# Two stacked adaptive FFN layers on one core: weights of tiles 8 to 15 fetched by row, gate batches of 4 and 12 tiles, VectorE's work in another order

## The chip, the cores and the metric

The kernel runs on one core of one Trainium2 chip. The metric is device microseconds (us) for one execution, the median of several runs. Before the change it is 159.57 us (3 runs, 159.55 to 159.61).

## The reference, cut to what matters

The input x has 64 samples of 32 rows and 512 columns, float32. Each sample has a session id (0 to 7) and a length. Two layers follow each other, and each adds its result to x. The session weights of a sample, `W_sess[id]`, are 32 rows of 64 numbers.

```
# layer 0: condition (what this change touches most), then a mixture of 4 low-rank experts
xm  = x * (row < length of the sample)
h   = gelu(einsum('bct,bch->bht', xm, W_sess[id]) + b_sess[id])
y   = (einsum('bht,hs->bst', h, W2) + b2) * (column < seq_len)
x   = x + sum_e softmax(top2(y @ Wr.T))[e] * (y @ A[e].T @ B[e].T)
# layer 1: a dense product plus a mixture of 8 experts, then an FFN whose weights are
# a base plus an inverse Fourier transform of masked coefficients
c   = x @ W.T + 2 * sum_e softmax(top2(x @ Wr1.T + 5 * onehot(id)))[e] * (x @ A1[e].T @ B1[e].T)
out = x + c @ W_base.T + b_base + 0.5 * c @ (update made from enc, coefs and masks)
```

## The kernel before, in words

The 64 samples make 16 tiles of 128 partitions (4 samples of 32 rows), and TensorE's work on them is written out by hand in this order.

**Head.** TensorE runs small products to be awake, gathers the session weights of tiles 0 and 1 and the biases.

**Front loop, 16 tiles.** For tile t TensorE does `layer_h(t)` (L849: three products, with x split into a high part xh and a low part xl), then `layer_y(t - 1)` (L867), then `layer_mid(t - 2)` (L881). ScalarE splits x (`split_x`, L341) and does the GELU (L378). VectorE makes xl (`split_x`, L508), masks y (`mask_y`, L532) and saves the router product (`save_mid`, L541). Each engine has one queue in program order, so "iteration t" of VectorE is `split_x(t + 2)`, the extra work of that t (L654 to L704), `mask_y(t - 1)` and `save_mid(t - 2)`.

**Gathers.** The session weights reach the tiles through TensorE: GpSimd writes 0/1 patterns (`select_half`, L273), TensorE multiplies `w_sess2` by them (`gather(k)`, L807, at the tiles of `GATHER_AT`, L176), and ScalarE spreads the result into `wg`, high and low part at once (`spread`, L358). Sets 3 and 4 are tiles 8 to 11 and 12 to 15.

**Beside the loop** run the weights of layer 1: `product_g` (L838) at tile 4, four `product_wb` (L895) at tiles 9 to 12, VectorE's `add_wb` (L525), the splits of W and W_base on ScalarE (`split_w`, `split_wb`, L367 to L376), their low parts on GpSimd (`low_part`, L281). `product_kept` (L829) at tile 0 makes the router's share of the masked bias; its result goes to memory and back into `mid` by SP's queue (L222 to L227), ahead of the loads of x for tiles 6 and later.

**Gates of layer 0.** VectorE ranks 4 experts for 8 tiles at a time (`EARLY`, L41; `rank_first`, `rank_second`, `gate0`, L583 to L610): the first batch in iterations 10 to 15, the second in the middle stage.

**Middle stage.** TensorE: `layer_y(15)`, `turn_gm(0)`, `layer_mid(14)`, then `product_m1(0)`, `layer_mid(15)`, and for d = 1 to 3 `deltas(0, d - 1)`, `product_m1(d)` (L905, L942), then `deltas(0, 3)`, `product_m2` (L921) and `turn_gm(1)`. `deltas(0, k)` waits for the VectorE step `add_delta(0, k - 1)` (L949, L632). VectorE's order here is L709 to L730, ScalarE's L454 to L463, GpSimd's L311 to L323.

**Output stage, 16 tiles.** `multiply`, `finish`, `turn_gh` (L994 to L1062), bound by TensorE.

What holds the four engines together is semaphores alone; a few waits are named in the steps:

```
for k in (3, 4):
    for j in range(2):
        pool.wait_ge(y_done, 2 * (k - 2) + j)
        select_half(k, j)
...
if t >= 2:
    pe.wait_ge(h_ready, 2 * (t - 1))
...
pe.wait_ge(x1_ready, NC * grp + k)
```

Of the kernel before, what the change touches and what calls it, by code (L numbers as in the profile page):

```python
# [8 lines left out]
def adaln_ffn(nc, x, x_t, ids, w_sess_in, b_sess, small_in, enc_in_, coef_in_, mask_in_, dft, w_in_, wbase_in_, ax_in_,  # L9
# [8 lines left out]
    P = 128  # L18
# [22 lines left out]
    EARLY = 2 * GT  # L41
# [6 lines left out]
    with ctx:  # L48
# [12 lines left out]
        widths = (C, 1, 1, 2, NB, NT, NC, E0, E1, 2, 2, 2, 2)  # L61
# [5 lines left out]
        seq_b, sess_tok = parts[4:6]  # L67
        t_col, rev0, lane1, pair, pair_low, enc_side, g_side = (a.bitcast(fp32) for a in parts[6:])
# [10 lines left out]
        wg = sb("wg", [P, NT, 2, 2, H], f32r)  # L79
        h_bias = sb("h_bias", [P, NB // 2])  # L80
# [39 lines left out]

        r0 = [sb(f"r0_{k}", [P, EARLY, E0]) for k in range(7)]
        s0 = [sb(f"s0_{k}", [P, EARLY]) for k in range(8)]
# [15 lines left out]

        more_in, first_saved = sem("more_in"), sem("first_saved")
# [36 lines left out]
        GATHER_AT = {0: 1, 2: 2, 6: 3, 8: 4}  # L176
# [6 lines left out]
        def _(sp):  # L183
# [78 lines left out]
        def _(pool):  # L262
# [67 lines left out]
        def _(act):  # L330
# [90 lines left out]
            for t in range(NT):  # L421
                gelu(t)
                if t == 0:
# [7 lines left out]
                if t == G_AT + 1:  # L431
# [7 lines left out]
                if t == 3:  # L439
                    act.wait_ge(ax_in, 16)  # L440
                    a.activation(mxh[:, :, 0:L1C], ax[:, :, :], ACT.Copy).then_inc(axh_ready, 1)
                if t == 5:
                    act.wait_ge(b0_in, 16)
                    a.activation(b0_h[:, :], b0_t[:, :], ACT.Copy, scale=SCALE0).then_inc(b0h_ready, 1)
                if t == 7:
                    act.wait_ge(b1_in, 16)
                    a.activation(b1_h[:, :, :], b1_t[:, :, :], ACT.Copy).then_inc(b1h_ready, 1)
# [4 lines left out]
                if t == 14:  # L452
                    tanh0(0)
            gmt_high(0)  # L454
            a.activation(table[:, 1:2], table[:, 0:1], ACT.Sigmoid).then_inc(table_used, 1)
            for k in range(NC):
                m1_high(k)
                x1_high(0, k)
                if k == 2:
                    tanh0(1)  # L460
            act.wait_ge(m2_done, 1)
# [22 lines left out]
        def _(dve):  # L484
# [39 lines left out]

            def add_wb(m):  # L525
# [40 lines left out]
            def first_equal(values, top_, eq, ranked):  # L566

                wide = [P, EARLY, E0]
                then0(v.tensor_reduce(top_[:, :], values, X, ALU.max))
                then0(v.tensor_tensor(eq[:, :, :], values, top_[:, :].unsqueeze(2).to_broadcast(wide), ALU.is_equal))  # L570
                then0(v.tensor_tensor(ranked[:, :, :], eq[:, :, :], rev0.unsqueeze(1).to_broadcast(wide), ALU.mult))

            def first_hot(ranked, best, hot):

                wide = [P, EARLY, E0]
                then0(v.tensor_reduce(best[:, :], ranked[:, :, :], X, ALU.max))
                then0(v.tensor_tensor(hot[:, :, :], ranked[:, :, :], best[:, :].unsqueeze(2).to_broadcast(wide), ALU.is_equal))

            def logits0(batch):

                return mid[:, batch * EARLY:(batch + 1) * EARLY, K0:NM]

            def rank_first(batch, part):  # L583

                if part == 0:
                    dve.wait_ge(mid_saved, EARLY * (batch + 1))
                    dve.wait_ge(first_saved, 1)
                    first_equal(logits0(batch), s0[0], r0[0], r0[1])
                else:
                    first_hot(r0[1], s0[1], r0[2])  # L590
                    then0(v.scalar_tensor_tensor(r0[3][:, :, :], r0[2][:, :, :], NEG, logits0(batch), ALU.mult, ALU.add))

            def rank_second(batch, part):

                if part == 0:
                    first_equal(r0[3][:, :, :], s0[2], r0[0], r0[1])
                else:
                    first_hot(r0[1], s0[3], r0[4])
                    v.tensor_tensor(s0[4][:, :], s0[2][:, :], s0[0][:, :], ALU.subtract).then_inc(gap0_ready, 1)

            def gate0(batch):

                wide = [P, EARLY, E0]
                dve.wait_ge(tanh0_ready, batch + 1)
                then0(v.tensor_scalar(s0[6][:, :], s0[5][:, :], 0.5, 0.5, ALU.mult, ALU.add))
                then0(v.tensor_scalar(s0[7][:, :], s0[5][:, :], -0.5, 0.5, ALU.mult, ALU.add))
                then0(v.tensor_tensor(r0[5][:, :, :], r0[2][:, :, :], s0[6][:, :].unsqueeze(2).to_broadcast(wide), ALU.mult))
                then0(v.tensor_tensor(r0[6][:, :, :], r0[4][:, :, :], s0[7][:, :].unsqueeze(2).to_broadcast(wide), ALU.mult))
                v.tensor_tensor(gates0[:, batch * EARLY:(batch + 1) * EARLY, :], r0[5][:, :, :], r0[6][:, :, :],
                                ALU.add).then_inc(gates0_ready, 1)  # L610
# [36 lines left out]
            spread_first()  # L647
            for k in range(NC):
                v.tensor_scalar(t_mask[:, k, :], seq_b, t_col[:, k:k + 1], None, ALU.is_gt).then_inc(prep, 1)
            split_x(1)  # L650
            for t in range(NT + 1):
                if t + 2 < NT:
                    split_x(t + 2)
                if t == 0:  # L654
# [3 lines left out]
                                    mask[:, :, :, :].rearrange("p e k r -> p (e k r)"), ALU.mult).then_inc(wsum_step, 1)  # L658
                if t == 1:
# [8 lines left out]
                if t == 3:  # L668
# [3 lines left out]
                    v.tensor_scalar(lang[:, :, :], lang[:, :, :], LANG_BIAS, None, ALU.mult).then_inc(lang_ready, 1)  # L672
                if t == G_AT + 1:
# [3 lines left out]
                if t == G_AT + 3:  # L677
                    dve.wait_ge(g_high, 1)
# [487 lines left out]
```

## Time and profile before

| | us |
|---|---|
| median of 3 runs | 159.57 |
| the profiled execution | 159.42 |
| its span, first to last instruction | 157.1 |
| TensorE busy in the span | 150.2 (96%) |
| VectorE | 113.7 (72%) |
| ScalarE | 68.9 (44%) |
| GpSimd | 48.5 (31%) |
| DMA, mean rate | 115 GB/s |

A row of a timeline gives start, length, engine, line, operation, output and inputs, how many instructions are merged, and in brackets how long the engine sat idle before it and for whom. Engines are PE (TensorE), PEld (its weight loads), DVE (VectorE), ACT (ScalarE), POOL (GpSimd) and SPq (SyncE's DMA queue). Times are us from the start of the span. TensorE's granted clock is full in every slice.

### The profile page before, as it was taken

How to read it: one execution, taken by the hardware profiler on the slowest of the kernel's cores; microseconds unless marked ns; L12 is line 12 of the kernel's file. 1: busy time of each engine (PE TensorE's matmuls, PEld its weight loads, DVE VectorE, ACT ScalarE, POOL GpSimd, SP SyncE). 2: the span in 40 equal slices, each digit the busy share in tenths (PEclk: the TensorE clock that was granted, in tenths of full speed). 3: DMA queues.
4: the chain of work that ended last, by engine and by line, in shares of the span. 5: the costliest groups of instructions: out<-in, count | busy, mean ns of one | idle time of the engine just before them, and what ended most of it. 6: DMA issues, size and time to landing. Idle time of an engine off the chain costs nothing.

```text
span 157.1 us, 3967 instructions
## 1 busy us (share of the span) xinstructions
PE 150.2 (96%) x1552; PEld 132.3 (84%) x1552; DVE 113.7 (72%) x319; ACT 68.9 (44%) x154; POOL 48.5 (31%) x50
## 2 busy tenths in 40 slices
PE   6979999999999699999999999999999999999992
PEld 6958787887777587888999899999999898999991
DVE  2797747799999764866757767777867686765663
ACT  0879778997898451344222230222032211211120
POOL 1440522032679570334236302333233113300000
PEclk9999999999999999999999999999999999999999
DMA  4976999795004300000430114511101110112105
GB/s 126 330 253 172 292 308 391 270 381 161 4 4 113 159 0 4 0 0 0 136 131 6 67 67 123 215 67 67 67 0 71 67 69 2 67 67 71 67 0 200
DMA packets 8513, 18.03 MB, mean 115 GB/s; under 512 B 1320, under 2 KB 2096, under 8 KB 7984
## 3 DMA queue, kind: packets, MB, share of 16 engines
q1 hardware_dynamic: 7616, 16.85, 31.3%
q10 hardware_dynamic: 880, 0.94, 1.7%
q8 instruction: 12, 0.20, 0.5%
q14 instruction: 5, 0.04, 0.1%
HBM read 13.58 MB, written 4.21 MB: 113 GB/s over the span
## 4 chain that ended last, share of the span: by engine, by line
PE 81%; DVE 12%; issue 5%; POOL 0%; DVEq 0%; POOLq 0%
PE bank L1032 36%; PE bank L1002 8%; PE bank L917 7%; PE bank L877 5%; PE bank L951 5%; PE bank L862 5%; PE bank L890 3%; DVE xl L513 3%; PE bank L956 3%; PE bank L824 2%; PE bank L927 2%; DVE wbase L530 2%; DVE mid L549 1%; PE bank L845 1%; PE bank L938 1%
## 5 line engine op out<-in xcount | busy, mean ns | idle before, releaser
L467 ACT ACTIVATE g<-top 128x1 f32<-128x1 f32 x16 | 4.7, 294 | 56.0 <-DVE top L750 56.0
L384 ACT ACTIVATE hact<-bank,h_bias 128x512 f32<-128x512 f32 x32 | 20.2, 685 | 6.1 <-PE bank L862 5.8
L1032 PE MATMUL bank<-mxh,x1h 128*128 128x392 f32 (+1 forms) x64 | 20.7, 323 | 0.0
L1032 PE MATMUL bank<-mxh,wb_h 128*128 128x392 f32 (+1 forms) x64 | 20.6, 322 | 0.0
L877 PEld LDWEIGHTS bank<-small,hact 128*64 128x64 f32 x512 | 16.2, 138 | 4.6 <-issue 4.0
L1032 PE MATMUL bank<-mxh,x1l 128*128 128x392 f32 (+1 forms) x64 | 20.0, 312 | 0.0
L1032 PE MATMUL bank<-mxl,wb_h 128*128 128x392 f32 (+1 forms) x64 | 19.9, 312 | 0.0
L1032 PE MATMUL bank<-mxh,wb_l 128*128 128x392 f32 (+1 forms) x64 | 19.9, 311 | 0.0
L1032 PE MATMUL bank<-mxl,x1h 128*128 128x392 f32 (+1 forms) x64 | 19.8, 310 | 0.0
L300 POOL TENSOR_TENSOR wb_l<-w_nat,wb_h 128x512 fp32r<-128x512 f32 x8 | 10.3, 1290 | 29.0 <-ACT wb_h L401 29.0
L300 POOL TENSOR_TENSOR x1l<-xt,x1h 128x512 fp32r<-128x512 f32 x8 | 10.3, 1288 | 26.4 <-ACT x1h L401 26.4
L877 PE MATMUL bank<-small,hact 128*64 128x64 f32 x512 | 18.4, 225 | 0.0
L1002 PE MATMUL bank<-m2h,wg 128*128 128x256 f32 x64 | 14.8, 296 | 0.1
L537 DVE TENSOR_TENSOR ysum<-bank,t_mask 128x512 f32<-128x512 f32 x16 | 11.0, 688 | 4.4 <-PE bank L877 4.2
L513 DVE TENSOR_TENSOR xl<-xn,xh 128x512 fp32r<-128x512 f32 x16 | 11.5, 725 | 2.3 <-ACT xh L346 2.3
L1002 PEld LDWEIGHTS bank<-m2h,wg 128*128 128x128 f32 x64 | 10.8, 188 | 2.8 <-DVE wg L777 2.4
L743 DVE TENSOR_TENSOR wbase<-bank,bias_b 128x256 f32<-128x256 f32 x32 | 12.0, 417 | 1.0 <-PE bank L1002 0.9
L1032 PEld LDWEIGHTS bank<-mxl,x1h 128*128 128x128 f32 x64 | 12.1, 188 | 0.4
L1032 PEld LDWEIGHTS bank<-mxh,x1h 128*128 128x128 f32 x64 | 12.0, 188 | 0.4
L1032 PEld LDWEIGHTS bank<-mxh,wb_h 128*128 128x128 f32 x64 | 12.1, 188 | 0.2
L1032 PEld LDWEIGHTS bank<-mxl,wb_h 128*128 128x128 f32 x64 | 12.1, 188 | 0.2
L777 DVE TENSOR_TENSOR wg<-bank,wg 128x128 fp32r<-128x128 f32 x16 | 4.7, 291 | 10.3 <-ACT wg L476 10.3
(133 smaller groups left out, 337.5 us busy)
## 6 DMA issues: line engine op xcount, KB each, us to landing
xn<-in_x SPq DMA_DIRECT2D x15, 256.0 KB, 4.7
out<-wbase SPq DMA_DIRECT2D x15, 256.0 KB, 2.0
xt<-in_x_t SPq DMA_DIRECT2D x2, 1024.0 KB, 5.3
w_nat<-in_x_t SPq DMA_DIRECT2D x2, 1024.0 KB, 5.1
wbase<-in_W_base SPq DMA_DIRECT2D x4, 256.0 KB, 6.2
w_nat<-in_W SPq DMA_DIRECT2D x4, 256.0 KB, 5.5
mid<-kept_rows SPq DMA_DIRECT2D x4, 136.0 KB, 3.6
xt<-in_dft SPq DMA_DIRECT2D x1, 512.0 KB, 5.5
```

The costliest lines, as they stand in the source:

```text
L300: g.tensor_tensor(x1l[grp % 2][:, k, :], xt[grp % 2][:, k, :], x1h[grp % 2][:, k, :].bitcast(fp32), ALU.subtract).then_inc(x1l_ready, 1)
L384: a.activation(hact[:, t % 3, j, :], bank_a[t % 2][j][:, :], ACT.Gelu, bias=h_bias[:, 2 * t + j:2 * t + j + 1]).then_inc(h_ready, 1)
L513: v.tensor_tensor(xl[:, t % 4, :], xn[:, t % 4, :], xh[:, t % 4, :].bitcast(fp32), ALU.subtract).then_inc(xl_ready, 1)
L537: v.tensor_tensor(ysum[:, t % 3, :, :, :], bank_y[t % 2][:, :].rearrange("p (k b c) -> p k b c", k=NC, b=QB), t_mask[:, :, t * QB:(t + 1) ...
L743: v.tensor_tensor(o_sb[:, u % 3, cols], src, bias_b[:, cols], ALU.add).then_inc((half_saved, out_saved)[h], 1)
L862: last = mm(bank_a[t % 2][j][:, :], wg[rows, t, part, :, :].rearrange("p b h -> p (b h)"), src[rows, t % 4, :], start=(step == 0), stop=(s ...
L877: last = mm(bank_y[t % 2][half * HP:(half + 1) * HP, k * P + j * 2 * C:k * P + (j + 1) * 2 * C], hact[:, t % 3, j, k * P + half * HP:k * P ...
L890: last = mm(bank_mid[half * HP:(half + 1) * HP, 0:NM], ysum[:, t % 3, k, half * QH:(half + 1) * QH, :].rearrange("p b c -> p (b c)"), rout ...
L917: last = mm(bank_m1[d % 2][:, :], a[:, k, at], b[:, k, :], start=(k == 0 and part == 0), stop=(k == NC - 1 and part == 2))
L951: last = mm(bank_x[:, :], b[:, k * P:(k + 1) * P], gmt[:, :], start=(part == 0), stop=(part == 1))
L1002: last = mm(dst, lhs[u % 3], rhs[:, cols], start=False, stop=False, skip_group_check=True)
L1032: last = mm(slots[t % 3][h][:, 0:(NX0, NX1)[h]], lhs[grp % 2][:, k, n * P:(n + 1) * P], rhs[:, k, half_x[h]], start=(k == 0 and part == 0) ...
```

## The change

The session weights of tiles 8 to 15 no longer go through TensorE. VectorE works out, for each partition and tile, the row of a table in memory (`find_rows`; a row of zeros stands at the end for masked rows); GpSimd issues 8 indirect transfers, each of 128 rows of 256 bytes; ScalarE spreads the rows into the high part, and VectorE makes the low part. With that, sets 3 and 4 lose their selects on GpSimd and their gathers on TensorE. The gate batches become tiles 0 to 3 and tiles 4 to 15. Several steps of VectorE, ScalarE and GpSimd, and two of SP and TensorE, stand elsewhere.

```
-    EARLY = 2 * GT
+    BATCHES = ((0, GT), (GT, NT))
...
-        GATHER_AT = {0: 1, 2: 2, 6: 3, 8: 4}
+        GATHER_AT = {0: 1, 2: 2}
+        ROWS_AT = {5: 3, 8: 4}
...
             sp.dma_start(dft_sb, dft).then_inc(dft_in, 16)
+            load_x(5)
             sp.wait_ge(kept_saved, 1)
             sp.dma_start(kept_rows.rearrange("b t n -> t b n"), kept[:, :]).then_inc(kept_out, 16)
-            load_x(5)
...
-            for k in (3, 4):
-                for j in range(2):
-                    pool.wait_ge(y_done, 2 * (k - 2) + j)
-                    select_half(k, j)
-            low_part(b1_l[:, :, :], b1_t[:, :, :], b1_h[:, :, :], (b1h_ready, 1), b1l_ready)
+            pool.wait_ge(row_ready, 1)
+            for k, (first, end) in enumerate(SETS[3:]):
+                for t in range(first, end):
+                    g.indirect_dma_start(w_raw[:, t - FROM, :], None, w_rows, bass.IndirectOffsetOnAxis(row_id[:, t:t + 1], 0)).then_inc(rows_in[k], 16)
...
-            for k in range(2, NC):
-                low_part(wb_l[:, k, :], wbase[:, k, :], wb_h[:, k, :], (wbh_ready, k + 1), wbl_ready)
+            low_part(wb_l[:, 2, :], wbase[:, 2, :], wb_h[:, 2, :], (wbh_ready, 3), wbl_ready)
             gate_l0(0)
+            low_part(wb_l[:, 3, :], wbase[:, 3, :], wb_h[:, 3, :], (wbh_ready, 4), wbl_ready)
+            low_part(b1_l[:, :, :], b1_t[:, :, :], b1_h[:, :, :], (b1h_ready, 1), b1l_ready)
+            x1_low(0, 0)
             low_part(mxl[:, :, 0:L1C], ax[:, :, :], mxh[:, :, 0:L1C], (axh_ready, 1), axl_ready)
+            x1_low(0, 1)
+            x1_low(0, 2)
             gate_l0(1)
-            for k in range(NC):
-                x1_low(0, k)
+            x1_low(0, 3)
...
+            def spread_rows(k):
+                first, end = SETS[k]
+                act.wait_ge(rows_in[k - 3], 16 * (end - first))
+                for b in range(2):
+                    a.activation(wg[:, first:end, 0, b, :], w_raw[:, first - FROM:end - FROM, :], ACT.Copy,
+                                 scale=pair[:, b:b + 1]).then_inc(spread_ready, 1)
...
+            def find_rows():
+                dve.wait_ge(more_in, 16)
+                v.tensor_scalar(row_f[:, :], sess_tok, float(C), in_quad, ALU.mult, ALU.add).then_inc(row_step, 1)
+                v.tensor_scalar(row_ok[:, :], lens_tok, in_quad, None, ALU.is_gt).then_inc(row_step, 1)
+                dve.wait_ge(row_step, 2)
+                v.scalar_tensor_tensor(row_f[:, :], row_f[:, :], float(-S * C), row_ok[:, :], ALU.add, ALU.mult).then_inc(row_step, 1)
+                dve.wait_ge(row_step, 3)
+                v.tensor_scalar(row_id[:, :], row_f[:, :], float(S * C), None, ALU.add).then_inc(row_ready, 1)
+
+            def spread_rows_low(k):
+                first, end = SETS[k]
+                dve.wait_ge(spread_ready, 2 * k)
+                for b in range(2):
+                    v.scalar_tensor_tensor(wg[:, first:end, 1, b, :], w_raw[:, first - FROM:end - FROM, :], pair[:, b:b + 1],
+                                           wg[:, first:end, 0, b, :].bitcast(fp32), ALU.mult, ALU.subtract).then_inc(spread_low, 1)
...
             spread_first()
+            split_x(1)
             for k in range(NC):
                 v.tensor_scalar(t_mask[:, k, :], seq_b, t_col[:, k:k + 1], None, ALU.is_gt).then_inc(prep, 1)
-            split_x(1)
...
+                if t == 0:
+                    find_rows()
...
-                if t in (10, 11):
-                    rank_first(0, t - 10)
-                if t in (12, 13):
-                    rank_second(0, t - 12)
+                if t in (8, 9):
+                    rank_first(0, t - 8)
+                if t in (10, 11):
+                    rank_second(0, t - 10)
+                if t - 1 in ROWS_AT:
+                    spread_rows_low(ROWS_AT[t - 1])
...
             rank_first(1, 0)
             rank_first(1, 1)
+            rank_second(1, 0)
             plus_one(1)
-            rank_second(1, 0)
+            rank_second(1, 1)
             m1_low(1)
             add_delta(0, 1)
-            rank_second(1, 1)
             plus_one(2)
             m1_low(2)
+            gate0(1)
             add_delta(0, 2)
             plus_one(3)
             m1_low(3)
             add_delta(0, 3)
-            gate0(1)
...
-                if t == 0:
-                    product_kept()
                 if t >= 1:
                     layer_y(t - 1)
+                if t == 1:
+                    product_kept()
```

Not shown, but part of it: `layer_h(t)` from tile 8 on also waits for `spread_low`; VectorE's split of the encoder rows (L682 to L687, two instructions) goes from iteration 8 to iteration 4, ScalarE's copy ahead of it (L433) from tile 5 to tile 1; VectorE's two `b0_l` instructions (L696 to L702) go from iteration 9 to behind the loop, either side of `gmt_low(0)`; `gate0(0)` goes from iteration 15 to 14, `tanh0(0)` from 14 to 12. On ScalarE the copy of `kept` goes from tile 0 to tile 1, the splits of `b0`, `b1` and `ax` from tiles 5, 7 and 3 to behind the loop: `b0_h` ahead of `gmt_high(0)`, `b1_h` between `m1_high(0)` and `x1_high(0, 0)`, and the `ax` part of `mxh` behind `x1_high(0, 0)`; `tanh0(1)` goes ahead of `x1_high(0, 2)`.

## Rows read from the trace of the kernel before

**Rows 1.** Windows: length, then PE, PEld, DVE, ACT, POOL busy, clock, DMA, GB/s.

```profile
25.47:34.95 9.48, 9.48 (x183) 7.88 (x179) 7.95 (x15) 9.40 (x18) 2.09 (x2) 1.00 0.91 339
34.95:52.27 17.32, 16.08 (x317) 12.17 (x313) 16.88 (x36) 14.35 (x26) 11.00 (x8) 1.00 0.32 102
57.50:74.88 17.38, 17.38 (x93) 13.92 (x90) 11.85 (x32) 6.98 (x13) 5.32 (x6) 1.00 0.00 1
```

**Rows 2.** The chain that ended last, front: start, us, what.

```profile
8.98 0.99 issue
...
16.11 0.89 PE bank L862 x6
17.00 1.08 PE bank L877 x32
18.08 0.48 PE bank L890 x16
...
26.45 1.04 PE bank L824 x8
...
45.97 1.22 DVE r L571
```

**Rows 3.** Timeline of TensorE, 50 to 54 us.

```profile
52.27 0.70 PE L890 MATMUL bank<-small,ysum 128*64 128x68 f32 x16 [1.24 <-DVE mid L549]
```

**Rows 4.** Timeline of VectorE, 7 to 10 us.

```profile
7.22 2.64 DVE L649 TENSOR_SCALAR t_mask<-id_b 128x64 f32<-128x64 int32 x4
```

**Rows 5.** Timeline of SP's queue, 10 to 15 us.

```profile
10.91 0.63 SPq L223 DMA_DIRECT2D kept_rows<-kept  x1
...
14.56 0.94 SPq L188 DMA_DIRECT2D xn<-in_x  x1
```

**Rows 6.** Timeline of ScalarE, 18 to 20 us.

```profile
19.14 0.63 ACT L346 ACTIVATE xh<-xn 128x512 fp32r<-128x512 f32 x1 [0.85 <-DMA xn<-in_x]
```

**Rows 7.** Groups by line and form, first 100 us: count, then busy us, mean ns.

```profile
L363 ACT ACTIVATE wg<-bank,id_b 128x512 fp32r<-128x512 f32 x6 | 3.8, 688 | 0.0
...
L284 POOL TENSOR_TENSOR mxl<-ax,mxh 128x544 fp32r<-128x544 f32 x1 | 1.3, 1342 | 0.0
...
L681 DVE SCALAR_TENSOR_TENSOR mxl<-wsum,id_b,gm 128x512 fp32r<-128x512 f32 x1 | 0.8, 750 | 0.0
```

**Rows 8.** Timeline of VectorE and GpSimd, 32 to 52 us.

```profile
32.59 1.50 DVE L685 TENSOR_SCALAR gm<-mxl,id_b 128x512 f32<-128x512 f32 x1
...
48.85 0.67 DVE L530 TENSOR_TENSOR wbase<-wbase,bank 128x512 f32<-128x512 f32 x1
...
50.16 1.17 DVE L599 TENSOR_TENSOR s<-s,s 128x8 f32<-128x8 f32 x1
...
48.32 2.98 POOL L284 TENSOR_TENSOR wb_l<-wbase,wb_h 128x512 fp32r<-128x512 f32 x2
```

**Rows 9.** Timeline of ScalarE, 60 to 63 us.

```profile
60.94 0.60 ACT L406 ACTIVATE mxh<-bank 128x512 fp32r<-128x512 f32 x1 [1.85 <-DVE bank L616]
```

**Rows 10.** Timeline of VectorE and GpSimd, 62 to 68 us.

```profile
62.98 0.19 DVE L570 TENSOR_TENSOR r<-mid,s 128x32 f32<-128x32 f32 x1
...
63.65 1.27 DVE L577 TENSOR_TENSOR r<-r,s 128x32 f32<-128x32 f32 x1
...
65.19 0.30 DVE L616 TENSOR_TENSOR bank<-bank,ident 128x128 f32<-128x128 f32 x1
...
66.83 0.68 DVE L637 TENSOR_TENSOR xt<-xt,bank 128x512 f32<-128x512 f32 x1
...
63.59 1.29 POOL L300 TENSOR_TENSOR x1l<-xt,x1h 128x512 fp32r<-128x512 f32 x1 [5.31 <-ACT x1h L401]
```

**Rows 11.** The chain that ended last, middle stage: start, us, what.

```profile
65.12 2.81 PE bank L917 x12
67.93 0.47 PE bank L951 x2
...
74.88 2.13 PE bank L1032 x12
```

More of the change, by code:

```diff
@@ L66, in adaln_ffn @@
         delta, p_col, in_quad, quad_no = (a.bitcast(fp32) for a in parts[0:4])
-        seq_b, sess_tok = parts[4:6]
-        t_col, rev0, lane1, pair, pair_low, enc_side, g_side = (a.bitcast(fp32) for a in parts[6:])
+        seq_b, sess_tok, lens_tok = parts[4:7]
+        t_col, rev0, lane1, pair, pair_low, enc_side, g_side = (a.bitcast(fp32) for a in parts[7:])
         t_mask = sb("t_mask", [P, NC, NB])
@@ L119, in adaln_ffn @@
         mid_first = sb("mid_first", [P, LATE, NM])
-        r0 = [sb(f"r0_{k}", [P, EARLY, E0]) for k in range(7)]
-        s0 = [sb(f"s0_{k}", [P, EARLY]) for k in range(8)]
+        r0 = [sb(f"r0_{k}", [P, WIDEST, E0]) for k in range(7)]
+        s0 = [sb(f"s0_{k}", [P, WIDEST]) for k in range(8)]
         gates0 = sb("gates0", [P, NT, E0])
@@ L137, in adaln_ffn @@
         o_sb = wbase
+        row_step, row_ready, spread_low = sem("row_step"), sem("row_ready"), sem("spread_low")
+        rows_in = [sem(f"rows_in{k}") for k in range(len(SETS) - 3)]
         more_in, first_saved = sem("more_in"), sem("first_saved")
@@ L410, in tanh0 @@
                 act.wait_ge(gap0_ready, batch + 1)
-                a.activation(s0[5][:, :], s0[4][:, :], ACT.Tanh, scale=-0.5).then_inc(tanh0_ready, 1)
+                n = BATCHES[batch][1] - BATCHES[batch][0]
+                a.activation(s0[5][:, 0:n], s0[4][:, 0:n], ACT.Tanh, scale=-0.5).then_inc(tanh0_ready, 1)
             split_x(0)
@@ L438, in _ @@
                     spread(GATHER_AT[t])
[L439 to L447, printed above, removed]
+                if t in ROWS_AT:
+                    spread_rows(ROWS_AT[t])
                 if 9 <= t < 9 + NC:
@@ L451, in _ @@
                     split_wb(t - 11)
-                if t == 14:
+                if t == 12:
                     tanh0(0)
+            act.wait_ge(b0_in, 16)
+            a.activation(b0_h[:, :], b0_t[:, :], ACT.Copy, scale=SCALE0).then_inc(b0h_ready, 1)
             gmt_high(0)
@@ L457, in _ @@
                 m1_high(k)
-                x1_high(0, k)
+                if k == 0:
+                    act.wait_ge(b1_in, 16)
+                    a.activation(b1_h[:, :, :], b1_t[:, :, :], ACT.Copy).then_inc(b1h_ready, 1)
                 if k == 2:
                     tanh0(1)
+                x1_high(0, k)
+                if k == 0:
+                    act.wait_ge(ax_in, 16)
+                    a.activation(mxh[:, :, 0:L1C], ax[:, :, :], ACT.Copy).then_inc(axh_ready, 1)
             act.wait_ge(m2_done, 1)
@@ L597, in rank_second @@
                 else:
-                    first_hot(r0[1], s0[3], r0[4])
-                    v.tensor_tensor(s0[4][:, :], s0[2][:, :], s0[0][:, :], ALU.subtract).then_inc(gap0_ready, 1)
+                    first_hot(r0[1], s0[3], r0[4], n)
+                    v.tensor_tensor(s0[4][:, 0:n], s0[2][:, 0:n], s0[0][:, 0:n], ALU.subtract).then_inc(gap0_ready, 1)
             def gate0(batch):
-                wide = [P, EARLY, E0]
+                first, end = BATCHES[batch]
+                n = end - first
@@ L612, in plus_one @@
+                then0(v.tensor_tensor(r0[6][:, 0:n, :], r0[4][:, 0:n, :], s0[7][:, 0:n].unsqueeze(2).to_broadcast(wide), ALU.mult))
+                v.tensor_tensor(gates0[:, first:end, :], r0[5][:, 0:n, :], r0[6][:, 0:n, :], ALU.add).then_inc(gates0_ready, 1)
             def plus_one(d):
@@ L708, in _ @@
                     save_mid(t - 2)
+            dve.wait_ge(ident_ready, 1)
+            v.tensor_copy(b0_l[K0:P, :].rearrange("p (a n) -> p a n", n=HP),
+                          ident[HP:P, 0:HP].unsqueeze(1).to_broadcast([HP, D // HP, HP])).then_inc(b0l_ready, 1)
             gmt_low(0)
+            dve.wait_ge(b0h_ready, 1)
+            v.scalar_tensor_tensor(b0_l[0:K0, :], b0_t[0:K0, :], SCALE0, b0_h[0:K0, :].bitcast(fp32), ALU.mult,
+                                   ALU.subtract).then_inc(b0l_ready, 1)
             plus_one(0)
@@ L855, in layer_h @@
                 else:
-                    pe.wait_ge(spread_ready, 2 * [first <= t < end for first, end in SETS].index(True))
+                    k = [first <= t < end for first, end in SETS].index(True)
+                    pe.wait_ge(spread_ready, 2 * k)
+                    if k >= 3:
+                        pe.wait_ge(spread_low, 2 * (k - 2))
                 if t >= 2:
@@ L1110, in laid_out @@
     d = x.shape[2]
-    quads = ids.reshape(-1, 4).T.repeat(32, axis=0)
+    quads, quad_lens = (v.reshape(-1, 4).T.repeat(32, axis=0) for v in (ids, a["_lenS"]))
     rows = np.concatenate([ids, a["_lenS"]])
```

86 lines of the change are left out of this document (41 added, 45 removed).

## The prediction

> **What bounds the kernel now.** I read the busy shares first: TensorE is at 96%, so the time is TensorE's work plus the few places where it waits. The windows then show three stages. From 57.50 us on TensorE never pauses in the middle stage, and VectorE fills 11.85 us of 17.38 [rows 1]. In the front loop a plain tile costs TensorE 0.89 + 1.08 + 0.48 = 2.45 us, a gather of four tiles comes on top with 1.04 us [rows 2]. VectorE is nearly as full as TensorE from 34.95 to 52.27 us (16.88 of 17.32 us), and at its end TensorE stands for 1.24 us waiting for `save_mid` [rows 1, 3]. The chain of waits says what made VectorE late: among others a ranking step that lasts 1.22 us where such a step normally lasts 0.19 [rows 2, 10]. Clock is 1.00 in every stretch, so it is no term here. The kernel's time is therefore where TensorE starts its middle stage (57.50), plus the middle stage (to 74.88, [rows 11]), plus an output stage that the change leaves as it is.
>
> **Front: head.** TensorE waits 0.99 us before `product_kept` [rows 2], because `t_mask` is ready only at 7.22 + 2.64 = 9.86 us [rows 4]. With `split_x(1)` ahead of `t_mask` and `product_kept` one tile later, tile 1 starts behind the gather and the wait disappears; the product itself stays. I take 0.9 us. VectorE gets four small `find_rows` steps in iteration 0, some 0.2 us each (a small step is 0.19 [rows 10]), 0.9 us with their waits; they end near 12.3 us and are covered, as `mask_y(0)` is wanted only near 14.7 us. If that cover were gone, 0.9 us would be lost.
>
> **Front: x for tile 6.** The copy of `kept` now stands behind the second GELU on ScalarE, near 12.7 us instead of 10.91 [rows 5]. SP's queue waits for it with all later loads behind it, so x of tile 6, issued 14.56 - 10.91 = 3.65 us behind it, goes out near 16.35 us. It was wanted at the moment it landed, 19.14 us, 4.6 us after issue [rows 5, 6], so it will land near 20.95. The later x loads had more than that to spare, except tile 7. VectorE's iteration 4 ends near 24.4 us with the encoder steps in it, TensorE wants its result at 24.1: 0.3 us of the 0.9 are lost, 0.6 are left. `load_x(5)` ahead of the wait costs nothing, as tile 5's data then land earlier.
>
> **Front: gathers.** Two gathers of 1.04 us leave TensorE [rows 2]: 2.1 us, if nobody else sets the pace. Check: from 25.47 to 34.95 us VectorE works 7.95 us [rows 1]; the encoder pair leaves it (1.50 + 0.75, [rows 7, 8]) and one pair of `spread_rows_low` comes (half the elements of the 0.75 us step in [rows 7], so 2 x 0.38): 6.5 us, against 7.4 us for TensorE. ScalarE had 9.40 us; four 0.69 us spreads [rows 7] and three splits of 0.63 [rows 6] go, two 0.92 us spreads of rows come: near 6.6 us. From 34.95 to 52.27 VectorE had 16.88 us; `b0_l` goes (a full and a half step, 1.1 us by [rows 7]), the two blocked ranking steps (about 1.0 each beyond their 0.2 us) mostly go because ranking starts two iterations earlier, one `spread_rows_low` pair comes: 14.5 us against 16.1 for TensorE; ScalarE has 14.35. So TensorE sets the pace, with little room, and the 1.24 us wait [rows 3] goes too. Sum: 0.6 + 2.1 + 1.24 = 3.9 us; I take off 0.2 for tile 7's data and a busy ScalarE: **3.7 us**, middle stage from 53.8 us. The gate batch of 4 tiles has the same number of steps as one of 8, so it saves next to nothing.
>
> **Front: the indirect transfers.** No row shows one. Lower bound for GpSimd: nothing on the path, since it is idle between its selects and `w_l`. Upper bound: each holds GpSimd like the dearest full-tile work near it, 1.34 us [rows 7], 8 in a row, 10.7 us from 12.3 to 23.0 us; the first four would land well ahead of tile 8 (29.8 us). I take no cost, since the gap on GpSimd that they fill is longer than either. Their 1024 pieces share the queues with the x loads at a DMA share of 0.91 and more [rows 1]; that is inside my 0.2 us. The Trainium skill (DMA: Bandwidth & Descriptors, Anatomy of one DMA) gives about 2.0 us plus bytes at 436 GB/s for one transfer from GpSimd's queue, so by that page 32 KB would land 2.1 us after issue and the sum would be the same.
>
> **Middle stage.** Times here are on the clock of before. VectorE's 12-tile ranking follows `add_delta(0, 0)` at 62.8 us, now nine steps ahead of `plus_one(1)` instead of six. GpSimd used to have one `x1_low` in that stretch; now `b1_l`, `x1_low(0, 0)` and the `ax` part stand there back to back. `b1_h` can start only behind `m1_high(0)` (60.94 + 0.60, [rows 9]), so GpSimd is taken from 62.2 us for three times 1.3 us, to 66.2. What that does: a VectorE step with two SBUF inputs that starts while GpSimd runs is held to the end of GpSimd's step. The 0.2 us step at 63.65 lasted 1.27 us and ended with GpSimd's 63.59 + 1.29; the one at 50.16 ended with GpSimd's pair at 51.30 [rows 8, 10]. So: the first comparison starts at 63.0 and ends at 63.7; the product behind it is held to 65.1, the next comparison to 66.5; the last four steps are free. `plus_one(1)` comes at 67.45, not 65.19, and `add_delta(0, 1)` ends at 69.75, not 67.51 [rows 10]. `deltas(0, 2)` needed it at 67.93 [rows 11]: TensorE stands 1.85 us. `gate0(1)`, five steps and 1.0 us, now stands ahead of `add_delta(0, 2)`, which then ends at 73.5; TensorE, ready at 73.05, loses 0.5 more. The rest is covered: `gate_l0(1)` ends with `product_m2`, and `x1_low(0, 3)` near 78.2 is wanted at 78.8. `b0_h` and `b0_l` (0.6 and 1.1 us) are hidden behind the last `layer_mid` steps and `product_m1(0)`, which runs 2.8 us. **Loss 2.35 us.** Its bounds are 0.3 (no step is held) and 3.4 us (a hold in `gate0(1)` as well).
>
> **Sum.** 157.1 - 3.7 + 2.35 = 155.75 us of span; the profiled execution had 159.42 - 157.1 = 2.32 us around its span: 158.07. It stood 0.15 us under the median, so **158.2 us**.
>
> **Rule against row.** The rows say that a held step waits for GpSimd's whole step. The Trainium skill (SBUF: State Buffer, Who interferes with whom) limits this to VectorE steps with two SBUF inputs, or in a two-port mode, against a GpSimd step that reads SBUF; the trace agrees, as `add_wb`, with an input in PSUM, took 0.67 us beside GpSimd's pair [rows 8]. By that page a transfer prepared on GpSimd can be starved by VectorE's two-port steps too; the sum would still be the same, as the rows are early.
>
> **Rivals.**
> - *The holds don't line up* (GpSimd's three steps lie otherwise): nine steps of 0.22 us end at 64.8, ahead of 65.19; the middle stage loses 0.35 at most. 159.57 - 3.7 + 0.35 = 156.2 us. For it: one hold of before disappears. Against: all holds in the trace follow the rule. Chance 0.22.
> - *VectorE, ScalarE or late x data keep the pace*: the gathers' 2.1 us are gained only by a third. Front gain 2.3, 159.6 us. For it: ScalarE is within 1 us of TensorE everywhere; tile 7's load has under 1 us to spare. Chance 0.15.
> - *Slower: issuing an indirect transfer holds VectorE.* It reads its row numbers in SBUF. Between 12.3 and 22.6 us VectorE has eight steps with two SBUF inputs; held by back-to-back GpSimd steps of 1.3 us [rows 7], each waits half of one, 0.65 us,, 5.2 us, of which 2.7 are slack. 158.2 + 2.5 = 160.7 us. It decides once a transfer holds longer than about 0.5 us. Chance 0.20.
> - *The rows come too late*, and TensorE waits at tile 8 or 12: past 160 us. GpSimd would have to take over 2 us each. Chance 0.03.
>
> **Numbers.** The forecast has 0.40; its own range is 157.2 to 159.2. A measurement of this kernel tells 0.2%, 0.3 us, from no change. Faster holds the forecast and the first rival, 0.62; same takes most of the second, 0.13; slower is 0.25. The range that leaves 2 in 10 out is 156.0 to 160.7.
>
> **What would show it.** Right: `deltas(0, 0)`'s stage starts near 53.8 us; no gap for `save_mid` at the loop's end; two or three held ranking steps of 0.6 to 1.4 us behind `add_delta(0, 0)`, and TensorE idle some 1.9 us before `deltas(0, 2)`. Wrong: a middle stage of under 18 us, long `xl` steps between 12 and 23 us, or ScalarE idle for x at tile 7 or later.

## The result, and the profile after

The changed kernel takes 158.34 us (median of 19 runs, 157.06 to 159.43), the kernel before 159.53 us in the same calls (19 runs, 159.40 to 159.94): ratio 0.9917, 95% interval 0.99 to 0.9933. It is faster by 1.2 us, and its runs spread over 2.4 us where those of before spread over 0.5. The profiled execution took 158.50 us, its span is 156.2 us, 0.9 less than before. Ratios leave out the runs that lie more than 1.5% above the fastest of their kernel: one of these 19, one of the kernel with both middle-stage edits below, and three (160.68 to 160.92 us) of the kernel with 9 pairs of first products, whose other nine have a median of 158.55 us.

The time is where the middle stage starts plus how long it lasts. The chain that ended last shows both (start, us, what): the first row is the start of the middle stage, 57.57 on the chain of before; the last is the start of the output stage, 74.88 before [rows 11].

```profile
54.84 3.00 PE bank L961 x12
...
70.20 0.73 PE bank L995 x2
70.93 2.79 PE bank L971 x12
...
74.16 2.18 PE bank L1076 x12
```

The front gained 57.57 - 54.84 = 2.73 us. The middle stage lasts 19.32 us where it lasted 17.31, which gives back 2.0. TensorE's waits in the changed kernel (total us, times, longest): the one for `mid` at the loop's end [rows 3] is gone, the one before `product_kept` too, and a new one of 1.4 us for `add_delta(0, 1)` (L678) is there.

```profile
PE bank L1000 <- POOL ident L274: 1.6, 1, 1.6
PE bank L995 <- DVE xt L678: 1.4, 1, 1.4
PE bank L947 <- DVE wbase L567: 0.5, 1, 0.5
```

**Middle stage.** VectorE's timeline. The three long ranking steps are the ones to look at:

```profile
60.25 0.50 DVE L607 TENSOR_TENSOR r<-mid,s 128x48 f32<-128x48 f32 x1
...
61.26 0.95 DVE L614 TENSOR_TENSOR r<-r,s 128x48 f32<-128x48 f32 x1
62.24 1.28 DVE L630 SCALAR_TENSOR_TENSOR r<-r,mid 128x48 f32<-128x48 f32 x1
63.56 0.20 DVE L606 TENSOR_REDUCE s<-r 128x12 f32<-128x48 f32 x1
...
64.29 0.30 DVE L657 TENSOR_TENSOR bank<-bank,ident 128x128 f32<-128x128 f32 x1
```

And GpSimd's in the same stretch:

```profile
59.39 1.30 POOL L291 TENSOR_TENSOR b_l<-b_t,b_h 128x512 fp32r<-128x512 f32 x1 [6.54 <-ACT b_h L473]
60.85 1.30 POOL L307 TENSOR_TENSOR x1l<-xt,x1h 128x512 fp32r<-128x512 f32 x1 [0.17 <-ACT x1h L418]
62.10 1.36 POOL L291 TENSOR_TENSOR mxl<-ax,mxh 128x544 fp32r<-128x544 f32 x1
```

Each long step ends 0.06 us behind a step of GpSimd: 60.75 behind 60.69, 62.21 behind 62.15, 63.52 behind 63.46. Unheld, such a step takes 0.21 us, so the holds cost 0.29 + 0.74 + 1.07 = 2.1 us of VectorE. `plus_one(1)` (L657) starts at 64.29, which is 67.02 on the clock of before.

**Front loop.** The transfers, on GpSimd's timeline; there are eight, the last starts at 22.04:

```profile
12.80 1.30 POOL L317 DMA_INDIRECT w_raw<-in_W_rows,row_id  x1 [2.70 <-DVE row_id L552]
14.41 1.07 POOL L317 DMA_INDIRECT w_raw<-in_W_rows,row_id  x1 [0.30 <-issue]
15.79 0.94 POOL L317 DMA_INDIRECT w_raw<-in_W_rows,row_id  x1 [0.31 <-issue]
```

VectorE beside them, with steps of two SBUF inputs, and two `xl` steps of the second half of the loop:

```profile
13.98 0.68 DVE L532 TENSOR_TENSOR xl<-xn,xh 128x512 fp32r<-128x512 f32 x1
...
16.15 0.68 DVE L532 TENSOR_TENSOR xl<-xn,xh 128x512 fp32r<-128x512 f32 x1
...
42.52 1.62 DVE L532 TENSOR_TENSOR xl<-xn,xh 128x512 fp32r<-128x512 f32 x1
...
45.46 1.62 DVE L532 TENSOR_TENSOR xl<-xn,xh 128x512 fp32r<-128x512 f32 x1
```

Beside the transfers an `xl` step takes its usual 0.68 us. The two late ones, and two more (36.60, 1.25 us and 39.79, 0.93 us), each end 0.54 or 0.55 us behind a `w_l` step of GpSimd: 42.52 + 1.62 = 44.14 against the end of the row below, 43.60.

```profile
42.31 1.29 POOL L291 TENSOR_TENSOR select<-w_nat,select 128x512 fp32r<-128x512 f32 x1 [2.13 <-ACT select L388]
```

These holds came at places that the prediction did not look at. What they cost is best read from the starts of `layer_y(t)` on TensorE, the 16 rows of L922 with x32 (L877 before), where a plain tile takes 2.46 us and one with `product_wb` 2.88:

| start, us | y(0) | y(1) | y(5) | y(7) | y(8) | y(15) |
|---|---|---|---|---|---|---|
| before | 11.46 | 14.47 | 27.41 | 33.38 | 35.85 | 55.25 |
| changed | 10.71 | 14.21 | 26.12 | 31.04 | 33.53 | 52.52 |
| ahead | 0.75 | 0.26 | 1.29 | 2.34 | 2.32 | 2.73 |

The head brings 0.26 once `product_kept` has run in iteration 1, each dropped gather 1.03 to 1.05, and from y(8) on, where 1.24 us of wait disappear, only 0.41 are won: the changed kernel slips by 0.53 us from y(9) to y(10) and by 0.55 us from y(11) to y(12).

### The profile page after: what moved, and what is told of

The parts are those of the page before. It is cut to its first block, busy times and chain, and to the rows that moved or that the text cites. A ratio compares the mean times of both kernels' runs of the same rounds, so it can differ in the third digit from the quotient of the medians.

```text
span 156.2 us, 3948 instructions
## 1 busy us (share of the span) xinstructions
PE 149.3 (96%) x1536; PEld 131.1 (84%) x1536; DVE 113.8 (73%) x327; ACT 67.4 (43%) x154; POOL 51.9 (33%) x54
## 4 chain that ended last, share of the span: by engine, by line
PE 82%; DVE 12%; issue 2%; ACT 1%; POOL 0%; POOLq 0%; DVEq 0%
PE bank L1076 37%; PE bank L1046 8%; PE bank L922 8%; PE bank L907 7%; PE bank L995 4%; PE bank L935 4%; PE bank L1000 3%; DVE xl L532 3%; PE bank L961 2%; PE bank L971 2%; PE bank L866 1%; PE bank L887 1%; PE bank L982 1%; DVE xt L678 1%; DVE wbase L567 1%
## 5 line engine op out<-in xcount | busy, mean ns | idle before, releaser
L922 PEld LDWEIGHTS bank<-small,hact 128*64 128x64 f32 x512 | 16.2, 138 | 5.2 <-issue 3.6
L922 PE MATMUL bank<-small,hact 128*64 128x64 f32 x512 | 18.4, 225 | 0.0
L532 DVE TENSOR_TENSOR xl<-xn,xh 128x512 fp32r<-128x512 f32 x16 | 14.0, 877 | 4.0 <-ACT xh L355 4.0
```

The source lines that it names most:

```text
L532: v.tensor_tensor(xl[:, t % 4, :], xn[:, t % 4, :], xh[:, t % 4, :].bitcast(fp32), ALU.subtract).then_inc(xl_ready, 1)
L922: last = mm(bank_y[t % 2][half * HP:(half + 1) * HP, k * P + j * 2 * C:k * P + (j + 1) * 2 * C], hact[:, t % 3, j, k * P + half * HP:k * P ...
```

## Experiments

Every kernel was timed in five rounds beside the kernel before. The ratio is to that kernel.

**Middle stage: which steps of GpSimd, and which order.** First, the two low parts that are not urgent are taken out of the ranking's way:

```
+ ScalarE, behind the copy to b0_h: copy to b1_h, copy to mxh[ax]
- ScalarE, the same two, between m1_high(0) and m1_high(1)
  GpSimd:
- x1_low(0, 0)
  low_part(mxl[ax])
+ x1_low(0, 0)
```

> The splits of b1 and ax on ScalarE and GpSimd stand ahead of the middle stage, as an undo of that part of the change; VectorE's order stays. Theory (VectorE's ranking steps with two SBUF inputs are held by three GpSimd steps back to back): of the three held steps behind add_delta(0, 0) (0.50, 0.95, 1.28 us) at most one stays long, plus_one(1) comes 1 to 2 us earlier in its stage, TensorE's 1.4 us wait for add_delta in front of the third deltas product disappears or shrinks below 0.4 us, and the time falls by 1.0 to 1.5 us against the changed kernel, to about 157.1 us. Rival (the wait comes from VectorE's order: three more ranking steps ahead of plus_one(1) and the gate ahead of add_delta(0, 2)): the wait stays at 1 us or more and the time stays near 158.3 us.

157.78 us (156.81 to 158.27, 5 runs), ratio 0.9887 (0.9871 to 0.9902). The middle stage lasts 18.24 us instead of 19.32, the wait is 0.4 us instead of 1.4, and of the three held steps one is left (60.35, 1.23 us, behind `x1_low(0, 0)`). The mechanism is shown: holds go when GpSimd's steps go. The time fell by only 0.6 us where 1.0 to 1.5 were expected, and its interval overlaps that of the changed kernel, so it is the length of the stage that shows the gain.

Second, GpSimd is left alone and VectorE goes back to its old order:

```
+ plus_one(1)
  rank_second(1, 0)
- plus_one(1)
- rank_second(1, 1)
  m1_low(1); add_delta(0, 1)
+ rank_second(1, 1)
  plus_one(2); m1_low(2)
- gate0(1)
  add_delta(0, 2)
+ gate0(1)
```

> Only VectorE's order in the middle stage is undone: rank_second(1, 0) behind plus_one(1), rank_second(1, 1) behind add_delta(0, 1), the gate behind add_delta(0, 2). Theory (held steps): the holds are in rank_first, ahead of plus_one(1) in either order, so they stay; only the three free ranking steps (0.65 us) and the gate (1.0 us) leave the path. The wait for add_delta(0, 1) falls from 1.4 to about 0.8 us, the later one goes, and the time falls by 0.5 to 1.1 us, to about 157.5 us. Rival (order alone): no wait of over 0.2 us is left, the time falls by 1.9 us or more.

157.95 us (157.12 to 158.81, 6 runs), ratio 0.9901 (0.987 to 0.9931). The three steps are held as before (0.50, 0.94, 1.29 us), but three fewer steps stand ahead of `plus_one(1)`, and the middle stage lasts 18.79 us. Its wait for `add_delta(0, 1)` is 0.8 us, as expected, but a second one of 0.3 us is left; here too the time alone overlaps that of the changed kernel.

Both together:

> Both edits of the two runs above. Theory: the middle stage, 19.3 us in the changed kernel and 17.3 us before the change, comes back to 17.3 to 17.6 us with no wait of TensorE in it, and the time is about 156.4 us (1.9 us under the changed kernel). Rival (the stage lost its time elsewhere, in TensorE's own products): it stays over 18.3 us.

156.96 us (156.15 to 159.11, 6 runs), ratio 0.9821 (0.9801 to 0.9841), a middle stage of 17.7 us: 1.6 us of the 2.0 given back are there again, and the time falls by 1.4 us where 1.9 were expected. GpSimd's early steps now meet another step of VectorE: the first of `b0_l`, 0.42 us elsewhere, takes 1.21 us here and lies on the chain. Whether this is the missing 0.4 us was not tested.

**Head.** The four edits of the head are undone, all else is the changed kernel:

```
  VectorE: - split_x(1)   t_mask (4 steps)   + split_x(1)
  TensorE: product_kept() in iteration 0, ScalarE's copy of kept too
  SP:      - load_x(5)    wait and kept rows  + load_x(5)
```

> The head as before the change: split_x(1) behind t_mask, product_kept at tile 0, the copy of kept at tile 0, load_x(5) behind the kept rows; all else as changed. Theory (the new head took TensorE's 0.99 us wait away, but lays bare when the warm-up products end, which differs from run to run): the time is 0.2 to 0.9 us over the changed kernel's median, near 158.8 us, and the runs scatter less (changed kernel 157.06 to 159.43 us; before 159.40 to 159.94 us), within 1 us. Rival (the scatter comes from the x data or the indirect transfers): the scatter stays over 2 us.

157.76 us (157.64 to 157.77, 4 runs), ratio 0.9886 (0.9871 to 0.99). By the medians the old head is 0.6 us faster than the new one (the two intervals touch at 0.99), and the spread falls from 2.4 to 0.13 us. The spread was expected to fall, the time was expected to rise by 0.2 to 0.9 us, and that missed. The last experiment below makes the same undo with both middle-stage edits in, and there the intervals lie apart: 156.15 against 156.96 us, ratios 0.9769 to 0.9795 against 0.9801 to 0.9841. Why the spread falls, the first products show. TensorE's first row, of the changed kernel:

```profile
1.56 5.41 PE L1000 MATMUL bank<-ident 128*128 128x128 f32 x26 [1.56 <-POOL ident L274]
```

The same 26 products took 4.51 us in the profiled execution of before. The granted clock reads 1.00 in both; windows show 16 products up to 4.5 us before the change and 15 after it, then 11 between 4.5 and 5.5 us before and 6 after. Across the profiled executions of the kernels with 13 pairs they took 4.51 to 5.74 us, with no order by kernel. With the new head tile 0's `layer_y` follows them one to one: it starts at 9.91 us for 4.61 or 4.62, at 10.14 for 4.84, 10.48 for 5.17, 10.71 for 5.41 and 11.04 for 5.74. With the old head it starts at 11.46 for 4.51 to 4.63 and at 11.61 to 11.64 for 5.39 to 5.72, because the wait for `t_mask` takes the delay up. The two rows of that wait, with first products of 4.53 us (the kernel with the head undone)

```profile
9.97 0.66 PE L877 MATMUL bank<-small,t_mask 128*64 128x68 f32 x8 [0.96 <-issue]
```

and of 5.45 us (the encoder kernel without row transfers, below):

```profile
10.12 0.67 PE L834 MATMUL bank<-small,t_mask 128*64 128x68 f32 x8 [0.20 <-issue]
```

So the 0.99 us wait of before [rows 2] was a cushion. Taking it out gains at most 1.1 us when the products are quick and 0.1 when they are slow (`layer_y(1)` at 14.54 us for 5.74 with both middle-stage edits, at 14.66 for 5.72 in the encoder kernel below). Even when quick it is lost again by the loop's end: with 4.62 us the kernel with early low parts starts `layer_y(1)` 1.06 us ahead of this one (13.41 against 14.47) and `layer_y(15)` 0.21 us behind it (51.87 against 51.66). This kernel's `xl` steps all take 0.68 us between 12 and 44 us; those of the other are held, up to 1.63 us. What decides is which of the two engines starts first. This kernel:

```profile
36.16 0.68 DVE L532 TENSOR_TENSOR xl<-xn,xh 128x512 fp32r<-128x512 f32 x1
...
36.26 1.73 POOL L291 TENSOR_TENSOR select<-w_nat,select 128x512 fp32r<-128x512 f32 x1 [13.20 <-ACT select L388]
```

and the changed kernel:

```profile
36.60 1.25 DVE L532 TENSOR_TENSOR xl<-xn,xh 128x512 fp32r<-128x512 f32 x1
...
36.02 1.28 POOL L291 TENSOR_TENSOR select<-w_nat,select 128x512 fp32r<-128x512 f32 x1 [12.94 <-ACT select L388]
```

With the old head three of the `xl` steps start 0.06 to 0.17 us ahead of GpSimd's `w_l` step, and it is GpSimd's step that grows, to 1.66 to 1.77 us. In the changed kernel `w_l` starts 0.21 to 0.90 us ahead, takes 1.28 us, and VectorE is held. The price shows in the time from the start of `layer_y(1)` to that of `layer_y(15)`:

| | us |
|---|---|
| before | 40.78 |
| changed | 38.31 |
| changed, with early low parts / old ranking order / both | 38.46 / 38.74 / 38.87 |
| changed, head undone / that and both | 37.19 / 37.19 |

So with the old head the loop gains 3.59 us, and with only the head undone TensorE never waits between 30 and 54 us; in the four kernels with the new head 1.1 to 1.7 us of this are lost. Whether the earlier TensorE or the later x of tiles 6 and 7 turns the order of the two engines round is not separated.

Two more on the head. SP loads x of tile 6 ahead of its wait for the kept rows:

```
  load_x(5)
+ load_x(6)
  wait for kept, kept rows, mid rows
- load_x(6)
```

> The changed kernel with x of tile 6 loaded ahead of SP's wait for the kept rows. Theory A (the late x of tile 6, for which ScalarE idles 2.7 us and VectorE 2.9 us, costs the front 0.3 to 0.9 us because VectorE then has no lead left when GpSimd holds its splits from tile 10 on): the idle gaps go, the wait for x moves to tile 7 at the most, the middle stage starts 0.3 to 0.9 us earlier relative to the end of the warm-up, the time falls to about 157.8 us. Theory B (TensorE is busy all the while from 8 to 33 us, so the gap costs nothing): no change against 158.3 us.

157.79 us (156.85 to 159.04, 7 runs), ratio 0.9903 (0.9869 to 0.9937). The wait for x moves to tile 7 (22.58 us, 2.90 idle for the transfer), and TensorE waits for x in neither kernel; the runs overlap with those of the changed kernel, so the times don't decide between the two theories. `layer_y(4)` to `layer_y(5)` takes its plain 2.46 us. Beside the kernel with early low parts, whose first products took the same 4.6 us and whose `layer_y(1)` starts at the same moment (13.41 against 13.40 us), this one starts `layer_y(15)` 0.54 us earlier. Its runs still spread over 2.2 us.

Fewer first products:

```
- WARM_UP, KEEP_WARM = 13, 2
+ WARM_UP, KEEP_WARM = 9, 2
```

> The changed kernel with 9 warm-up products instead of 13. Theory A (the changed head follows the end of the warm-up directly, and that end moves between 6.1 and 7.3 us from run to run): the first gather starts near 5 us, the first tile 0.5 to 1.0 us earlier, the time falls to about 157.6 us and the runs scatter less than 2 us. Theory B (TensorE runs its products at a lower rate until some 5 us have gone by, and with fewer of them early it stays at that rate for longer): the gathers and the first tile's products take up to twice as long, and the time stays or rises.

159.31 us (157.71 to 160.92, 12 runs), ratio 0.9939 (0.9911 to 0.9967). The 18 products took 4.11 us, at the slow pace to their end: 7 between 4.5 and 5.5 us. The profiled execution (159.88 us) starts its middle stage at 56.27, 1.4 us later than the changed kernel, and the runs spread over 3.2 us. By the ratios the kernel can't be told from the changed one, and the gain and the smaller spread that the first theory expected are not there. The second theory missed too, as the gathers and tile 0's products take their usual time. The trace shows what takes the lead: TensorE stands for 1.01 us up to 12.26 us, waiting for `spread`, which stands on ScalarE behind the split of tile 3, whose x lands at 10.78. So `layer_y(1)` starts at 14.19 us as in the changed kernel (14.21). Then x of tile 6, queued behind the kept rows, is split at 21.92 us instead of 20.91, and `layer_y(4)` to `layer_y(5)` takes 3.23 us.

**Transfers.** The kernel before with the transfers and what they need, every order as it was:

```
- GATHER_AT = {0: 1, 2: 2, 6: 3, 8: 4}
+ GATHER_AT = {0: 1, 2: 2}; ROWS_AT = {5: 3, 8: 4}
+ find_rows(), 8 indirect transfers, spread_rows, spread_rows_low
```

> The kernel before with one part of the change alone: the weights of tiles 8 to 15 by indirect transfers (find_rows, spread_rows, spread_rows_low, no gathers 3 and 4 and no selects for them), every other order as before. Theory A (before the change VectorE was as full as TensorE from 35 to 52 us, so two gathers less on TensorE meet VectorE as the bound, which even gets 1.8 us more work): the middle stage starts 0.4 to 1.2 us earlier, the time is 158.4 to 159.1 us. Theory B (TensorE is the bound, the gathers' 2.1 us are gained in full): 157.4 us or less.

160.75 us (160.63 to 160.92, 5 runs), ratio 1.0073 (1.006 to 1.0086): slower, and both theories missed. TensorE lost two gathers and still came later, as it waits four times for `save_mid` and twice for `add_wb`:

```profile
PE bank L929 <- DVE mid L583: 2.8, 4, 1.2
PE bank L994 <- POOL ident L273: 1.6, 1, 1.6
PE bank L941 <- DVE wbase L564: 0.8, 2, 0.4
```

Its window from 29.51 to 54.00 us (length, then PE, PEld, DVE, ACT, POOL busy) says who sets the pace: VectorE, with 23.97 us of 24.49.

```profile
29.51:54.00 24.49, 20.90 (x420) 15.98 (x416) 23.97 (x46) 18.93 (x35) 11.38 (x8) 1.00 0.48 167
```

Next, the two encoder steps go to iteration 4, and ScalarE's copy for them to tile 1:

```
+ if t == 4: enc_parts, 2 steps
- if t == G_AT + 4: enc_parts, 2 steps
```

> The kernel before with the row transfers alone (160.75 us), and one more edit: ScalarE's copy of the encoder matrix in tile 1 and VectorE's two steps on it in iteration 4 instead of iteration 8. Theory A, VectorE set the pace in the second half of the loop: its 1.52 + 0.75 us leave that stretch, so 160.75 - 2.3 = 158.5 us (158.2 to 158.9), and the waits of `layer_mid` for `save_mid` shrink from 2.8 us to under 1. Theory B, ScalarE or GpSimd set it: 160.4 to 160.9 us, waits as long as before.

161.12 us (160.53 to 161.61, 6 runs), ratio 1.0092 (1.0071 to 1.0112): no gain, and outside both theories. VectorE has 2.3 us less there, but seven of its steps that start between 36.97 and 50.24 us are held, to 0.91 to 1.79 us, where the kernel above has four such steps. For instance:

```profile
36.97 1.78 DVE L529 TENSOR_TENSOR xl<-xn,xh 128x512 fp32r<-128x512 f32 x1
...
39.48 1.16 DVE L604 TENSOR_TENSOR r<-mid,s 128x32 f32<-128x32 f32 x1
...
43.34 1.20 DVE L625 SCALAR_TENSOR_TENSOR r<-r,mid 128x32 f32<-128x32 f32 x1
```

Then `b0_l` goes behind the loop as well:

```
- if t == 9: b0_l, 2 steps
+ behind the loop, around gmt_low(0): b0_l, 2 steps
```

> The same, and VectorE's two b0_l steps (1.39 + 0.68 us) behind the loop as well; ranking and gates stay in batches of 8 tiles where they were. Theory A: VectorE has room again, TensorE sets the pace, so 159.57 - 2.1 (two gathers) - 1.24 (wait at the loop's end) = 156.2 us, with up to 1 us of held steps on top: 156.2 to 157.4, and a middle stage as long as in the kernel before, 17.3 us. Theory B, the gates in batches of 4 and 12 are needed for the gain: 158.0 us or more, with TensorE waiting over 1 us for VectorE at the loop's end.

157.34 us (157.31 to 157.39, 4 runs), ratio 0.9863 (0.9849 to 0.9877). Two steps of 0.42 + 0.68 = 1.1 us gave 3.8 us, because the holds shrink with them: the held steps together last 6.4 us above their usual time in the kernel above and 3.6 us here, where three long ones are left (1.14 to 1.20 us) and four short ones of 0.47. From y(5) to y(13) `layer_y` now starts every 2.46 or 2.88 us. One wait is left, 1.2 us for `save_mid` at the loop's end, as in the kernel before: the time lies in the range of theory A, but its term of 1.24 us for this wait missed. The middle stage has its old 17.27 us.

Last, the same two moves with the four gathers kept:

> The kernel before, all four gathers on TensorE, with the encoder pair early and b0_l behind the loop. If the transfers are needed for the gain (theory A), only the 1.24 us wait at the loop's end goes: 158.2 to 158.7 us. If making room on VectorE is the whole gain (theory B): under 157.4 us.

159.45 us (159.28 to 159.55, 11 runs), ratio 0.9995 (0.9987 to 1.0004): no difference. The wait at the loop's end stays at 1.2 us, so both theories missed. The transfers are worth 159.45 - 157.34 = 2.11 us once VectorE has room, and the room alone is worth nothing.

**Holds in the loop.** GpSimd's four `w_l` steps wait for `xl` of tiles 12 to 15:

```
+ pool.wait_ge(xl_ready, 13 + k)     (15 + k for the second pair)
  low_part(w_l[k])
```

> The changed kernel with GpSimd's four w_l steps each made to wait for one more xl step of VectorE (tiles 12 to 15), so that they don't lie beside those steps. Theory A, the xl steps of 1.25 to 1.62 us at 36.6 to 45.5 us cost the front what was missing against the prediction: 157.3 us (157.0 to 157.7), and the xl steps there take 0.7 us. Theory B, VectorE makes up for them or other steps are held instead: 158.1 to 158.7 us.

157.70 us (157.03 to 157.84, 4 runs), ratio 0.9871 (0.9853 to 0.9888): at the edge of theory A. One `xl` step is still held (45.07, 1.20 us), and two of `gate0(0)` (0.97 and 1.21 us) where it was one. So part of the holds only moves. The profiled execution does not show the gain in the loop: from `layer_y(1)` to `layer_y(15)` it takes 38.38 us, the changed kernel 38.31, and its `layer_y(10)` comes 0.85 us late. That these holds cost the front is shown by the kernels with the old head, not by this run.

**All of it.** Low parts early, ranking in its old order, head undone:

> The changed kernel with three parts undone: the head, GpSimd's and ScalarE's low parts of b1 and ax ahead of the middle stage, and VectorE's ranking order. Theory (the three add up: the head undone gave 157.76 us with a scatter of 0.13 us, the middle stage comes back to 17.4 us from 19.3): about 156.0 us, scatter under 0.5 us. Rival (the parts overlap): 156.8 us or more.

156.15 us (156.03 to 156.25, 5 runs), ratio 0.9782 (0.9769 to 0.9795), as expected, with a spread of 0.22 us. It beats the kernels before and after the change by 3.5 and 2.2 us, with a middle stage of 17.73 us. TensorE's waits:

```profile
PE bank L998 <- POOL ident L274: 1.6, 1, 1.6
PE bank L875 <- issue: 0.9, 1, 0.9
PE bank L980 <- DVE xt L676: 0.3, 1, 0.3
```

## Why the prediction held, step by step

The forecast was 158.2 us; 158.34 were measured. Two of its terms gained 1.0 us less together than forecast, one loss was 0.35 us smaller, and the output stage, forecast unchanged, came 0.2 us shorter in the profiled execution. The sum was made for the profiled execution, as 158.07; that took 158.50. The total is better than its parts, and in part by luck: the errors cancel, and where the median lies hangs on first products whose length the forecast did not consider.

- **Head: forecast 0.9 us, less 0.3 for tile 6's data; measured 0.26 and no loss for these data.** The failed sentence is "I take 0.9 us". It took a wait away at its length in one execution, and did not ask what the wait covers: first products that last 4.51 to 5.74 us. By the medians the new head costs 0.6 us on the whole, and 0.8 us with both middle-stage edits in, as it brings holds back in the loop. Tile 6's data were split at 20.91 us (forecast 20.95) and tile 7's at 23.79, and they cost TensorE nothing in that execution: its `layer_y` starts keep their 2.46 us there. In those of the three kernels with middle-stage edits and the new head, y(4) to y(5) took 2.65 to 2.93 us, 3.23 with fewer first products, and 2.46 with x of tile 6 loaded first, so late x is worth up to 0.8 us in some executions.
- **Gathers: forecast 2.1, measured 2.08** in the starts of `layer_y`, and 2.11 between the two kernels that differ in the transfers alone. The condition, "if nobody else sets the pace", carried it: without the moves of `b0_l` and the encoder pair the same transfers made the kernel slower by 1.2 us.
- **VectorE at the loop's end: forecast 1.24 less 0.2, measured 0.41.** "TensorE sets the pace, with little room": VectorE's load was counted with its ranking steps freed, and the holds came back on `xl` steps (0.24 to 0.93 us above the usual 0.69, 2.7 us in four steps) and on one `gate0` step. With the head undone the same stretch of the loop, y(8) to y(15), gains 1.49 us, so the term was sound for the old head and failed with the new one. The 1.24 us wait went as forecast. The lighter load alone does not take it away: it is still there in both kernels that moved the encoder pair and `b0_l` but left ranking and gates where they were.
- **Transfers on GpSimd: forecast at no cost.** Each takes 0.94 to 1.30 us, inside the bounds of nothing and 1.34, with 0.30 us between them. The slower rival, a transfer that holds VectorE, is refuted by the 0.68 us steps beside them. They landed 6.4 us (median) after issue, beside loads of x that took 5.4 us; the first set was spread at 26.25 us. The estimate of 2.1 us from the Trainium skill (DMA: Bandwidth & Descriptors, Anatomy of one DMA) was not met by these transfers; the rows have until 29.8 us, so nothing hangs on it.
- **Middle stage: forecast 2.35 us lost, measured 2.0.** TensorE waits 1.44 us before `deltas(0, 2)` (forecast 1.85) and comes another 0.35 us later at the next one (forecast 0.5). `plus_one(1)` starts at 67.02 on the clock of before, not 67.45, as the three held steps end at 63.48, 64.94 and 66.25 us there, not 63.7, 65.1 and 66.5. The rule behind it, a VectorE step with two SBUF inputs is held to the end of GpSimd's step (the Trainium skill, SBUF — State Buffer, Who interferes with whom), agrees with the three long steps here. It is not the whole: steps with one tensor input are held as well, the `gate0` step of the loop (`TENSOR_SCALAR`, 48.39, 1.10 us) and the `CAST` of `b0_l` with early low parts (1.22 us), which fits the two-port modes that the Trainium skill names in the same section. The rival that the holds do not line up is refuted for this kernel.
- **Gates of 4 and 12 tiles.** The kernel with the head undone and the kernel with transfers, encoder pair and `b0_l` moved differ in the batches and the order of VectorE, ScalarE and GpSimd around them: 157.76 against 157.34 us. By the medians this part of the change costs 0.4 us (the intervals overlap), so no gain of it is shown as it stands. With the low parts early and the ranking in its old order it is worth 1.2 us, 157.34 against 156.15. Batches and order together take the 1.2 us wait from the loop's end and put 2.0 us into the middle stage.

Not settled: why the first products change their pace at another moment in each execution, and what makes up the rest of the changed kernel's spread of 2.4 us, as the products vary by 1.2. Only one execution of each kernel has a profile.

## What to carry to other kernels

A short wait near the start may be the cushion for something that varies; look at several executions before it is taken out. When work leaves one engine, another that is nearly full decides what comes of it: here the same transfers were worth +1.2 or -2.1 us, and 1.1 us of VectorE's work were worth 3.8, since a late VectorE also meets more of GpSimd's steps. Of two steps that meet, the one that starts first goes through: an order of two engines that is right by 0.1 us can turn when something upstream moves. Place GpSimd's steps that are wanted late beside VectorE steps that read PSUM, and away from chains of small ones that read SBUF twice.

## What the runs showed of the hardware

26 products of 128x128 took 4.51 to 5.74 us at the start of the kernel while the granted clock reads 1.00; the pace is 6 or 7 products per us up to 4.5 us in one execution and up to 5.5 us or later in others, then 10 or 11. No run shows why. An indirect transfer of 128 rows occupies GpSimd for 0.94 us at best and does not hold VectorE. A held VectorE step ends a fixed time behind GpSimd's: 0.06 us for one of 128x48, 0.55 us for one of 128x512. Where VectorE's step starts 0.06 to 0.17 us ahead of GpSimd's, VectorE keeps its 0.68 us and GpSimd's step grows from 1.28 to 1.66 us or more.
